# Unseen keys of self-attention masked behind the exponential on VectorE instead of ahead of it on TensorE

**Trace summary.** How to read it: one execution, slowest core, us unless ns; L and a number is a source line. 1 busy time by engine, 2 the same in 40 slices (tenths; PEclk the granted TensorE clock), 3 DMA queues, 4 the chain that set the end, 5 groups by cost and what they waited for, 6 DMA issues and landing times.

```text
span 1007.5 us, 18840 instructions
## 1 busy us (share of the span) xinstructions
PE 890.8 (88%) x7922; PEld 531.8 (53%) x7923; DVE 585.0 (58%) x1215; ACT 419.9 (42%) x523; POOL 142.4 (14%) x267
## 2 busy tenths in 40 slices
PE   1889999878788889999999899999998999998975
PEld 0646555443454545665665455655654456646644
DVE  2455776673777867457579666557656566651110
ACT  0223333222343256257523676267422775371220
POOL 2121211010111112002013111001210002010010
PEclk9988998988999999999999999999999999999988
DMA  6900000000000000010000000000000000000000
GB/s 195 359 1 2 2 2 1 1 2 1 1 2 1 1 1 1 1 43 1 2 22 22 2 1 1 1 23 1 1 21 2 1 1 2 22 1 21 1 21 22
DMA packets 15389, 20.36 MB, mean 20 GB/s; under 512 B 856, under 2 KB 13378, under 8 KB 15298
## 3 DMA queue, kind: packets, MB, share of 16 engines
q1 hardware_dynamic: 15298, 19.08, 5.7%
HBM read 14.88 MB, written 4.19 MB: 19 GB/s over the span
## 4 chain that ended last, share of the span: by engine, by line
PE 76%; DVE 14%; ACT 5%; issue 3%; POOL 0%; DVEq 0%; ACTq 0%
PE ps L2408 11%; PE ps L2387 10%; PE ps L1719 9%; PE ps L1810 8%; PE ps L1754 8%; PE ps L1946 8%; PE ps L1662 7%; DVE neg_max L1677 6%; PE ps L1657 3%; ACT arena L1735 2%; PE ps L1723 2%; PE ps L1915 2%; PE ps L1713 2%; PE ps L2088 2%; DVE arena L1884 1%
## 5 line engine op out<-in xcount | busy, mean ns | idle before, releaser
L1735 ACT ACTIVATE arena<-ps 77x1024 f32<-77x1024 f32 (+1 forms) x128 | 123.8, 1018 | 201.1 <-PE ps L1723 200.9
L1677 DVE TENSOR_REDUCE neg_max<-ps 128x16 f32<-128x1232 f32 (+1 forms) x96 | 165.1, 1720 | 68.4 <-PE ps L1662 67.6
L1764 DVE STREAM_TRANSPOSE arena<-ps 128x512 f32<-128x512 f32 x96 | 68.6, 715 | 154.1 <-PE ps L1754 154.0
L2387 PE MATMUL ps<-arena,w 128*128 128x512 f32 x256 | 122.4, 611 | 7.8 <-ACT arena L1926 7.5
L2408 PE MATMUL ps<-w_gated,arena 128*128 128x256 f32 x512 | 115.7, 382 | 5.0 <-ACT arena L2393 5.0
L2408 PEld LDWEIGHTS ps<-w_gated,arena 128*128 128x128 f32 x512 | 95.8, 190 | 25.0 <-issue 11.1
L1735 ACT ACTIVATE arena<-ps,key_bias 77x1024 f32<-77x1024 f32 x64 | 67.5, 1104 | 80.7 <-PE ps L1723 80.7
L1719 PE MATMUL ps<-arena,k_ctx_all 32*77 32x256 f32 x1024 | 79.3, 396 | 20.3 <-DVE neg_max L1677 19.3
L1926 ACT ACTIVATE arena<-ps,affine 128x512 f32<-128x512 f32 x64 | 46.2, 773 | 93.1 <-PE ps L1915 93.0
L2387 PEld LDWEIGHTS ps<-arena,w 128*128 128x128 f32 x256 | 45.8, 192 | 55.8 <-issue 48.3
L2416 DVE TENSOR_TENSOR arena<-arena,ps 128x256 f32<-128x256 f32 x32 | 13.5, 421 | 103.3 <-PE ps L2408 100.5
(11 more groups left out here) (155 smaller groups left out, 1248.8 us busy)
## 6 DMA issues: line engine op xcount, KB each, us to landing
out<-arena SPq DMA_DIRECT2D x8, 512.0 KB, 2.9
arena<-in_x SPq DMA_DIRECT2D x4, 512.0 KB, 5.2
arena<-in_x SPq DMA_DIRECT2D x2, 1024.0 KB, 11.5
w<-in_mlp_W SPq DMA_DIRECT2D x2, 1024.0 KB, 10.8
w_gated<-in_adaLN_W SPq DMA_DIRECT2D x1, 1536.0 KB, 7.9
arena<-in_mask SPq DMA_DIRECT2D x1, 1024.0 KB, 5.6
arena<-in_adaLN_W SPq DMA_DIRECT2D x1, 768.0 KB, 8.8
w_qkv<-in_qkv_W SPq DMA_DIRECT2D x1, 768.0 KB, 13.7
```

What stands on the lines that cost most here:

```text
L1677: nc.vector.tensor_reduce(peaks[:, self.n % 2, h, :, :, 2 * m:2 * m + 2], ps[:, 0:GROUPS, 0:4 * self.keys].rearrange("p i (t s k) -> p i t ...
L1735: nc.scalar.activation(weights_e[0:self.keys, o % 2, 2 * pair:2 * pair + 2] .rearrange("p i s q -> p (i s q)"), ps[0:self.keys, 2 * pair:2 ...
L1764: nc.vector.transpose(out_t[:, o % 2], ps[:, 4, :]).then_inc(out_read.sem, 1)
L2387: last = nc.tensor.matmul(bank_of(self.unit), w_1[:, c, self.f * P:(self.f + 1) * P], xT_mlp[:, c, :], start=(c == 0), stop=(c == C - 1))
```

**Old kernel.**

- median of 3 runs: 1009.56 us (1005.95 to 1011.46)
- profiled execution, its own time: 1009.52 us
- its span in the trace: 1007.5 us
- TensorE matmul busy: 890.8 us, 88%
- VectorE busy: 585.0 us, 58%
- ScalarE busy: 419.9 us, 42%
- GpSimd busy: 142.4 us, 14%
- chain that ended last, by engine: PE 76%, DVE 14%, ACT 5%, issue 3%

**Task.**

```python
def _attn(q, k, v, mask):
    scale = 1.0 / np.sqrt(HD)
    s = jnp.einsum('bqhd,bkhd->bhqk', q, k) * scale
    s = jnp.where(mask, s, jnp.finfo(s.dtype).min)
    a = jax.nn.softmax(s, axis=-1)
    return jnp.einsum('bhqk,bkhd->bqhd', a, v)
...
self_out = _attn(q, k, v, attn_mask[None, None]).reshape(b, s, d) @ attn_out_W
```

**Patch.** The mask matmuls ahead of the keyed scores of self-attention go, and so does the second, half-swapped copy of the turned mask. Instead `limit` takes, for each of the two halves of an octet's exponentials, the minimum with a mask that is 3e38 for seen keys and 0 for unseen ones, in place, on VectorE. It stands in VectorE's order right behind the maximum (`reduce`) of the octet three steps on, and the products wait for it. The masked scores for the maximum stay.

```diff
@@ scores
-                    if self.own:
-                        at = self.u * HALF + h * Q
-                        for i in range(GROUPS):
-                            mask = mask_swapped if i % 2 else mask_one
-                            for half in range(2):
-                                rows = slice(H * half, H * half + H)
-                                to = H - H * half if i % 2 else H * half
-                                nc.tensor.matmul(ps[to:to + H, i, :], ident_bf[rows, rows],
-                                                 mask[rows, at:at + Q].rearrange("p (o q) -> p o q", o=1)
-                                                 .to_broadcast([H, 2, Q]), start=True, stop=False)
...
-                                             self.q[rows, m, cols], start=not self.own, stop=False)
+                                             self.q[rows, m, cols], start=True, stop=False)
...
-                                                    start=False, stop=s == 1 or not self.own)
+                                                    start=False, stop=True)
@@
+                def limit(self, dve, o):
+                    if not self.own:
+                        return
+                    at = self.u * HALF + o // 2 * Q
+                    for pair in range(2):
+                        both = weights_e[:, o % 2, 2 * pair:2 * pair + 2].rearrange("p i s q -> p (i s) q")
+                        dve.wait_ge(exp_done.sem, 8 * self.n + 2 * o + pair + 1)
+                        if o + pair == 0:
+                            wait_evicted(dve, mask_turn)
+                        nc.vector.tensor_tensor(both, both, mask_limit[:, at:at + Q].rearrange("p (o q) -> p o q", o=1)
+                                                .to_broadcast([P, 4, Q]), ALU.min).then_inc(limited.sem, 1)
@@ products
-                    pe.wait_ge(exp_done.sem, 8 * self.n + 2 * o + 2)
+                    if self.own:
+                        pe.wait_ge(limited.sem, 2 * (4 * own_before[self.n] + o) + 2)
+                    else:
+                        pe.wait_ge(exp_done.sem, 8 * self.n + 2 * o + 2)
@@ MaskTurn
-                    for unit, to in zip(self.units, (mask_one, mask_swapped)):
-                        wait_full(dve, unit)
-                        nc.vector.tensor_copy(to, bank_of(unit).bitcast(BF16)).then_inc(evicted[unit[0]].sem, 1)
+                    wait_full(dve, self.unit)
+                    turned_mask = bank_of(self.unit).bitcast(BF16)
+                    nc.vector.tensor_scalar(mask_limit, turned_mask, 0.0, LARGEST, ALU.is_ge, ALU.mult)
+                    nc.vector.tensor_copy(mask_one, turned_mask).then_inc(evicted[self.unit[0]].sem, 1)
@@ the order of VectorE
                             of, k = step_in(4 * n + o)
                             if of is not None:
                                 of.reduce(dve, k)
+                            attend.limit(dve, o)
                             for piece in plan[n][2 * o + 1]:
                                 piece.dve(dve)
```

More of the change, by code:

```diff
@@ L23 @@
 SCALE = HD ** -0.5
+LARGEST = 3.0e38
 MASKED = -1e30
@@ L216, in build @@
         mean_step = signal("mean_step")
+        limited = signal("limited")
         def clear_signals():
@@ L1531, in build @@
             x_key = area(31488, 256).rearrange("p (c k) -> p c k", c=C)
-            mask_swapped = area(31744, 512, BF16)
+            mask_limit = area(31744, 512, BF16)
             k_tmp = rope_tmp[:, 0, :].rearrange("p (n c k) -> p n c k", n=2, c=C)
@@ L2294, in pe @@
                 def pe(self, pe):
-                    self.units = [take(), take()]
-                    self.unit = self.units[1]
+                    self.unit = take()
                     pe.wait_ge(mask_step.sem, 2)
-                    for unit in self.units:
-                        wait_free(pe, unit)
-                    one, two = (bank_of(unit).bitcast(BF16) for unit in self.units)
+                    wait_free(pe, self.unit)
+                    one = bank_of(self.unit).bitcast(BF16)
                     for t in range(T):
@@ L2303, in pe @@
                         last = nc.tensor.transpose(one[:, cols], mask_bias_1[:, t, :], ident_bf[:])
[L2304 to L2310, removed]
+                    last.then_inc(filled[self.unit[0]].sem, 1)
                 def dve(self, dve):
-                    for unit, to in zip(self.units, (mask_one, mask_swapped)):
-                        wait_full(dve, unit)
-                        nc.vector.tensor_copy(to, bank_of(unit).bitcast(BF16)).then_inc(evicted[unit[0]].sem, 1)
+                    wait_full(dve, self.unit)
+                    turned_mask = bank_of(self.unit).bitcast(BF16)
+                    nc.vector.tensor_scalar(mask_limit, turned_mask, 0.0, LARGEST, ALU.is_ge, ALU.mult)
+                    nc.vector.tensor_copy(mask_one, turned_mask).then_inc(evicted[self.unit[0]].sem, 1)
                     dve.wait_ge(tables_loaded.sem, 16)
@@ L2436, in build @@
                 slot_of[b, u, layer] = n
+            own_before = [sum(attend.own for attend in attends[:n]) for n in range(N)]
             def step_in(octet):
```

**After the run.** The edit cost 1.8% of the run time.

The changed kernel took 1028.85 us, median of 4 runs (1024.34 to 1033.57), against 1010.51 us for the kernel before (1005.95 to 1014.58, 4 runs). The ratio is 1.0182, 95% interval 1.0145 to 1.0219: slower by 1.8%, about 18 us. 1000.5 us had been predicted, in a range of 992 to 1009 us. The profiled execution took 1024.34 us, with a span of 1022.4 us.

The account below looks back on a forecast made before the run. TensorE was taken to set the pace, stopping mostly for VectorE's maximum. From 1009.6 us, 11.2 us won in 20 octets and 2 us lost to later VectorE pieces gave 1000.4 us; predicted 1000.5 us, between 992 and 1009 us.

Parts of the forecast that it names:

- The mask matmuls hold TensorE for 0.56 us in each of 32 octets, at most 17.9 us.: Self-attention on TensorE: removing eight mask matmuls per octet frees 0.56 us each, 17.9 us in all, the most the change brings.
- A minimum of the exponentials with the mask takes 1.16 us, a pair 2.3 to 2.4 us.: VectorE, each octet: two added minima of 128x1024 float32, estimated from a slope of 0.93 ns per element.
- In the 12 octets in which TensorE waits for the maximum, the pair takes away the gain and no more.: Octets with 16.0 us of waits: products could start some 2.2 us after, the pair lasts about 2.4 us; nothing counted.
- The step that failed: VectorE's norm centers, evictions and output's turn move 2.4 us back; 2 us of lost time taken for that.
- Where TensorE has work between the maximum and the scores, the pair fits and the gain is kept.: Octets with an early maximum: VectorE idle 4.33 us behind it, the pair fits; 20 octets at 0.56 us, 11.2 us won.
- The rival that was named: Waiting octets: VectorE has no room, 12 octets lose the whole pair, 28 us against 11 us won, about 1027 us; slower: 0.10.

**Why the prediction was wrong.**

The change takes mask matmuls off TensorE in self-attention and puts a pair of minima per octet (8 heads by 256 queries, four to an attention) on VectorE. The prediction was 1000.5 us, and 1028.85 us was measured, slower where faster was forecast. The main cause is the time of the pair in VectorE's order: of the 33.5 us that the pair costs, 24.9 us remain when nothing waits for its result. Whatever stands behind it comes later, TensorE waits for that, and TensorE's matmuls run slower as well.

- **The mask matmuls hold TensorE for 0.56 us in each of 32 octets, at most 17.9 us.** Right as a bound. With the minima left out the kernel took 995.30 us against 1010.3 us, a gain of 15.0 us. The forecast counted only 11.2 us of it, for the 20 octets in which the maximum was early.
- **A minimum of the exponentials with the mask takes 1.16 us, a pair 2.3 to 2.4 us.** Right: 1218 ns and 2.36 us.
- **In the 12 octets in which TensorE waits for the maximum, the pair takes away the gain and no more.** Wrong, by a smaller amount. TensorE waited 18 times, 12.5 us, for the pair ahead of the products. When nobody waited for it, the kernel got 8.7 us faster (11.0 us by the ratios). The 2.81 us that the forecast read from the mask matmuls to the products stood in a row at the lower clock, with 16 products in 1.74 us. At full clock (1.07 us) another octet, whose scores began as the maximum ended, had 1.86 us before the change and 2.27 us after it, so it lost 0.41 us.
- **The step that failed: "VectorE's later pieces (norm centers, evictions, the output's turn) move 2.4 us back, and I take 2 us of lost time for that".** No row stood behind the 2 us. In place of 2 us the loss was 24.9 us (21.7 us by the ratios): with a pair that nobody waits for in VectorE's order the kernel took 1020.20 us, without the pair 995.30 us. That is the main cause of the result. In the self-attentions VectorE was busy for 62% of the time before and for 83% after. Behind the pair stand the next maximum, the output's turn (its transposition ahead of the projection) and the gated weights of a projection, and TensorE waits for all three: with the pair that nobody waits for, these waits were 11.7 us longer than without a pair. Waits for GpSimd, slowed beside the minima, were 3.8 us, and the matmuls took 10.6 us longer.
- **Where TensorE has work between the maximum and the scores, the pair fits and the gain is kept.** Nearly right in one place: the two self-attentions with most other work went from 84.7 to 81.8 us, 2.9 us of at most 4.5 us. But one idle stretch of 4.33 us was carried over to 20 octets. The self-attention at 561.0 us, with little other work, lost 7.4 us.
- **What the sum had no term for: TensorE's clock.** Its mean over a run was 0.962 to 0.973 before and 0.948 to 0.955 after. A long stop can be followed by matmuls at half the clock: 2.93 us of idle time, then eight matmuls in 3.75 us in place of 1.97 us. The Trainium skill, page "TensorE: Matmul & The Clock Gate", section "HAM oscillation — how this bites in real kernels", describes a loop of waits and cold matmuls. This stop agrees with it, but not each one does: in the kernel before, a stop of 2.50 us ahead of 538.29 us lay in a stretch at a granted clock of 1.00. The clock's share can be estimated from the profiles. The same 7650 matmuls took 876.8 us without minima and 885.9 us in the changed kernel, 9.1 us of the 27.6 us by which its span is longer. The mean clocks (0.966 and 0.952) give an upper bound: the time at the lower level grows by about 2 x (0.048 x 1029 - 0.034 x 995) = 31 us, which can cost at most half of that, 16 us of the 33.5 us. No run held the clock fixed, so what lowered it, the waits alone or something else, stays open.
- **The rival that was named came out at 1027 us, near the measured time.** In it VectorE has no room in the 12 waiting octets and every delay reaches the next maximum. That is a part of what was found: the waits for the maximum rose by 6.1 us only, from 35.3 to 41.4 us. It left out the gated weights, the turn and the clock, so that its sum comes so near is largely luck.

Another place for the pair does not help. Moved ahead of the maximum, where VectorE often waits, the kernel took 1035.95 us: the waits for the maximum rose from 41.4 to 60.5 us. The length matters: over half the columns the pair lasts 1.29 us and cost 13.9 us in place of 33.5 us, with 3.9 us more idle time of TensorE in place of 18.5 us. And the trade is worse than its parts look. Taking the mask matmuls out brought 15.0 us alone, but 3.5 us with a pair on VectorE (1032.32 to 1028.85 us, not clear of the noise). TensorE's busy time fell by 14 us both times, but with the pair its idle time rose by 8.4 us, since a TensorE that arrives earlier waits for VectorE.

**What to carry to other kernels.**

Before work is moved to an engine that is idle for 40% of the span, read its busy share and the waits of the pacing engine in the stretch where the work lands, and list what stands behind the new work in that engine's order and who waits for it. If one of those is already waited for, as the maximum was 12 times here, take the length of the new work as a cautious price for each such place, not zero. Here that is 12 x 2.36 = 28 us, though the loss was not confined to those places. Price the two halves of a trade in separate kernels: what the relieved engine wins (15.0 us) can be worth much less once the other engine sets the pace (3.5 us).

**What the runs showed of the hardware.**

- **GpSimd's small operations took longer beside VectorE's minima.** While a minimum with two inputs in SBUF ran, GpSimd's small cast took 1.14 us in place of 0.21 us (567.92 us in the timeline after), nearly the length of one minimum; the means went from 209 to 520 ns and from 252 to 539 ns. The Trainium skill, page "SBUF — State Buffer", section "SBUF: two separate sides", says that a VectorE operation with two SBUF inputs and a GpSimd operation that reads SBUF exclude each other for a whole instruction; the trace agrees for GpSimd held up by VectorE, and does not show the reverse. What it cost was small here: with the pair that nobody waited for, TensorE waited 6 times, 3.8 us, for GpSimd, and in the changed kernel never. With the pair ahead of the maximum the cast was back at 209 ns and the kernel no faster.
- **The clock fell in places that the change doesn't touch.** The same cross-attention took 38.2 us at a granted clock of 1.00 in the kernel before and 43.7 us at 0.84 in the kernel without minima, with the same work. One kernel, with the pair over half the columns, took 999 to 1000 us at a mean clock of 0.964 to 0.968 and 1008 to 1011 us at 0.957 to 0.960. It was not isolated why; several microseconds of a comparison of two kernels can be this alone.
